# Graph network kernel: twelve TensorE columns in every fourth conv chunk, node products 128 rows deep, and an earlier copy of the second turned lot

## The edit

Three things. The conv loops take 12 columns on TensorE, and so 14 on GpSimd, in each fourth chunk; the loops over chunks are written out over four chunks instead of two, and in front of a chunk with more gathers its indices are written after the second sum instead of the first. ScalarE's copy of the second turned lot moves from behind the first two zones' one-hots into the middle of them, between the Abs and the Relu pass. The node products' operands are filled up with zeros from 81 to 128 rows, and in layers two and three they wait for h alone and no longer for its splitting as well.

```diff
-TP_CONV, TP_MAX = 11, 12
-TP_KEYS = max(TP_CONV, TP_MAX)
-TH = -(-TP_CONV // 2)
-LOTS = ((0, TH), (TH, TP_CONV))
+TP_CONV, TP_MAX = ((11, 11), (11, 12)), ((12, 12), (12, 12))
+TP_KEYS = max(sum(TP_CONV + TP_MAX, ()))
+TH = 6
+LOTS = {tp: ((0, TH), (TH, tp)) for tp in sum(TP_CONV, ())}
...
-        conv_w = sb("conv_w", [GB * D + 1, GB * CW])
-        lin_w = sb("lin_w", [GB * D + 1, 2, GB * D])
+        conv_w = sb("conv_w", [P, GB * CW])
+        lin_w = sb("lin_w", [P, 2, GB * D])
...
-        hs = slots(sb, "hs", [P, GB * D + 1])
-        hT = slots(sb, "hT", [GB * D + 1, P])
+        hs = slots(sb, "hs", [P, P])
+        hT = slots(sb, "hT", [P, P])
...
-                e.memset(hs[s][:, :], 1.0).then_inc(s_init.sem, 1)
+                e.memset(hs[s][:, 0:GB * D + 1], 1.0).then_inc(s_init.sem, 1)
+                e.memset(hs[s][:, GB * D + 1:P], 0.0).then_inc(s_init.sem, 1)
...
-            v_ready = s_v.n
+            v_ready = s_v.n if h_ready is None else h_ready
...
-                    e.copy(hT[s][:, :], pT[s][0:GB * D + 1, 0:P]).then_inc(s_hT[s].sem, 1)
+                    e.copy(hT[s][:, :], pT[s][:, 0:P]).then_inc(s_hT[s].sem, 1)
...
-                e.transpose(pT[s][0:GB * D + 1, 0:P], hs[s][:, :], ident[:, :]).then_inc(s_tr[s].sem, 1)
+                e.transpose(pT[s][:, 0:P], hs[s][:, :], ident[:, :]).then_inc(s_tr[s].sem, 1)
...
-                with e.Fori(0, iters) as i:
-                    for s in range(SLOTS):
-                        gate(e, "pool", s_idx[s], i + (b_idx[s] + 1))
-                        for t in range(steps):
+                with e.Fori(0, iters // len(steps)) as k:
+                    for q, s in itertools.product(range(len(steps)), range(SLOTS)):
+                        gate(e, "pool", s_idx[s], k * len(steps) + (q + b_idx[s] + 1))
+                        for t in range(steps[q][s]):
...
+            between()
             gate(e, "act", s_abs, at + 2)
...
-                if c3 is not None:
-
-                    gate(e, "act", s_gath, number(c1) * tp + (tp + b_gath))
-                    hots_begin(e, keyed, *c3, b_abs, tp)
-                act_turn(e, c1, 1)
-                if c3 is not None:
-                    hots_end(e, *c3, b_abs, tp)
+                if c3 is None:
+                    act_turn(e, c1, 1)
+                else:
+
+                    gate(e, "act", s_gath, picked(c1) + (far_of(c1) + b_gath))
+                    hots_begin(e, keyed, turn(c3), c3[2], b_abs, far_of(c3),
+                               lambda: act_turn(e, c1, 1))
+                    hots_end(e, turn(c3), c3[2], b_abs, far_of(c3))
...
-                    pool_columns_read()
+                    wider = c2 is not None and near_of(c2) > near
+                    if not wider:
+                        pool_columns_read()
                     next_picks(4)
                     lot_product(e, c, 1)
                     next_picks(5)
 
                     gate(e, "dve", s_multiplied, n * 2 + (b_mul + 2))
-                    m_tp = total(tg, T)
+                    m_tp = total(near, T)
                     need(m_tp)
+                    if wider:
+                        pool_columns_read()
...
+            h_ready = s_v.n if layer else None
             v_parts = parts_of_h()
...
-            table_product((s_w, s_w.n) if layer else (s_x, NODE_ALL))
+            table_product((s_w, s_w.n) if layer else (s_x, NODE_ALL), h_ready)
...
-    def diagonal(n, blocks, width, bias):
+    def diagonal(n, blocks, width, bias, deep=P):
 
-        out = np.zeros((n * D + 1, n * width), np.float32)
+        out = np.zeros((deep, n * width), np.float32)
```

More of the change, by code:

```diff
@@ L1 @@
+import itertools
 import numpy as np
@@ L30 @@
 PER_BANK = 512 // CW
-TP_CONV, TP_MAX = 11, 12
-TP_KEYS = max(TP_CONV, TP_MAX)
-TH = -(-TP_CONV // 2)
-LOTS = ((0, TH), (TH, TP_CONV))
+TP_CONV, TP_MAX = ((11, 11), (11, 12)), ((12, 12), (12, 12))
+TP_KEYS = max(sum(TP_CONV + TP_MAX, ()))
+TH = 6
+LOTS = {tp: ((0, TH), (TH, tp)) for tp in sum(TP_CONV, ())}
 PAIR = 2
-PIECES = [[(k, min(PAIR, b - a - k)) for k in range(0, b - a, PAIR)] for a, b in LOTS]
+PIECES = {tp: [[(k, min(PAIR, b - a - k)) for k in range(0, b - a, PAIR)] for a, b in lots] for tp, lots in LOTS.items()}
 TILES = 3
@@ L54 @@
 assert EPAD >= E and E > (P - 1) * STREAM and GROUPS * GB == NB and GROUPS % SLOTS == 0
-assert CHUNKS % SLOTS == 0 and CHUNKS <= P and LANES * NB == N and DIGITS == 3 and NEAR <= 2 * ZONES * ZONES
-assert all(len(p) == TILES for p in PIECES) and TH == PAIR * TILES and LOT + PAIR * ROW <= 512 and TP_MAX * D <= 2 * LOT and TP_CONV >= HEAD + 7 and PE_EDGES <= NB * D
+assert CHUNKS % (2 * SLOTS) == 0 and CHUNKS <= P and LANES * NB == N and DIGITS == 3 and NEAR <= 2 * ZONES * ZONES
+assert all(len(p) == TILES for lots in PIECES.values() for p in lots) and TH == PAIR * TILES and LOT + PAIR * ROW <= 512 and TP_KEYS * D <= 2 * LOT and min(sum(TP_CONV, ())) >= HEAD + 7 and PE_EDGES <= NB * D
 assert W0 * W1 * W2 == EPAD and LOOKS * LOOK == NB and W0 <= P and GB * (W1 + 1) <= 512
@@ L138, in build @@
         attr1 = [attr_pair[:, s * T:(s + 1) * T] for s in range(SLOTS)]
-        pe_attr = slots(sb, "pe_attr", [P, TP_CONV, FB])
+        pe_attr = slots(sb, "pe_attr", [P, TP_KEYS, FB])
         msg_flat = sb("msg", [P, 448])
@@ L278, in tt @@
             return e.tensor_tensor(out, a, b, op)
[L280 removed]
+        INIT_ALL = 2 + 5 * SLOTS
         def vector_start(e):
             for s in range(SLOTS):
[L285 removed]
+                e.memset(hs[s][:, 0:GB * D + 1], 1.0).then_inc(s_init.sem, 1)
+                e.memset(hs[s][:, GB * D + 1:P], 0.0).then_inc(s_init.sem, 1)
                 e.memset(scan[s][:, :, :], 0.0).then_inc(s_init.sem, 1)
@@ L419, in publish_h, with node_product @@
             on("vector")(lambda e: e.memset(sink[:, :], 0.0).then_inc(s_v.sem, 1))
-        def node_product(weights, width, evacuate, wait_weights=None):
-            v_ready = s_v.n
+        def node_product(weights, width, evacuate, wait_weights=None, h_ready=None):
+            v_ready = s_v.n if h_ready is None else h_ready
             b = {k: [c.n for c in cs] for k, cs in
@@ L489, in node_product, with table_product @@
                     bump(c, it)
-        def table_product(wait_weights):
+        def table_product(wait_weights, h_ready):
             def evacuate(pieces, it, b):
@@ L523, in evacuate @@
                 bump(s_tab)
-            node_product(conv_w, CW, evacuate, wait_weights)
+            node_product(conv_w, CW, evacuate, wait_weights, h_ready)
         def residual_product(weights):
@@ L578, in node_gather @@
             on("scalar")(act)
-            got = pool_gather(name, table, width, GB, iters, ready)
+            got = pool_gather(name, table, width, [[GB] * SLOTS], iters, ready)
             def vec_pair(e, i, last):
@@ L602, in load_keys, with hot_zones @@
                         ).then_inc(keyed.sem, 16)
-        def hot_zones(e, n, s, zones, b_abs, tp):
+        def hot_zones(e, n, s, zones, b_abs, tp, between=lambda: None):
             at = n * (2 * ZONES) + (b_abs + zones[0] * 2)
@@ L616, in hot_zones, with hots_begin @@
                              scale=hot_line[:, 0:1]).then_inc(s_abs.sem, 1)
-        def hots_begin(e, keyed, i, s, b_abs, tp):
+        def hots_begin(e, keyed, i, s, b_abs, tp, between=lambda: None):
             gate(e, "act", keyed, i * (16 * KEY_LOADS) + 16 * KEY_LOADS)
-            hot_zones(e, i * SLOTS + s, s, (0, 1), b_abs, tp)
+            hot_zones(e, i * SLOTS + s, s, (0, 1), b_abs, tp, between)
         def hots_end(e, i, s, b_abs, tp):
@@ L652, in act @@
                 for s in range(SLOTS):
-                    hots_begin(e, keyed, 0, s, b_abs, tp)
-                    hots_end(e, 0, s, b_abs, tp)
+                    hots_begin(e, keyed, 0, s, b_abs, tp[0][s])
+                    hots_end(e, 0, s, b_abs, tp[0][s])
             on("scalar")(act)
@@ L658, in edges @@
             tp = TP_MAX if is_max else TP_CONV
-            tg = T - tp
+            tg = [[T - k for k in pair] for pair in tp]
             iters = CHUNKS // SLOTS
-            first, last = (0, 0), (iters - 1, 1)
+            rounds = iters // 2
+            first, last = (0, 0, 0), (rounds - 1, 1, 1)
             b_free, b_run, b_hotk = ([c.n for c in cs] for cs in (s_free, s_run, s_hotk))
@@ L669, in edges, with turn, later, near_of @@
             stored = sem(f"s_stored_{name}")
-            def after(c):
-                i, s = c
-                return (i, 1) if s == 0 else (i + 1, 0)
-            def number(c):
-                return c[0] * SLOTS + c[1]
+            def turn(c):
+                return c[0] * 2 + c[1]
+            def later(c):
+                k, q, s = c
+                return (k, 1, s) if q == 0 else (k + 1, 0, s)
+            def number(c):
+                return turn(c) * SLOTS + c[2]
+            def near_of(c):
+                return tg[c[1]][c[2]]
+            def far_of(c):
```

(123 more changed lines are left out.)

## The computation

```python
src, dst = (edge_index[0], edge_index[1])
h = x
for i in range(N_LAYERS - 1):
    h = _nnconv(h, src, dst, edge_attr, edge_w[i], edge_b[i], root_w[i], root_b[i])
    h = _batchnorm(h, bn_gamma[i], bn_beta[i])
    h = jax.nn.relu(h)
h = _nnconv(h, src, dst, edge_attr, edge_w[-1], edge_b[-1], root_w[-1], root_b[-1])
h = jax.nn.relu(h)
return h @ pred_w + pred_b
...
# _nnconv
W = (edge_attr @ ew + eb).reshape(edge_attr.shape[0], x.shape[1], rw.shape[1])
xj = x[src]
msg = jnp.einsum('ei,eio->eo', xj, W)
agg = jax.ops.segment_sum(msg, dst, num_segments=x.shape[0])
return agg + x @ rw + rb
...
# second network
msg = inputs[src] * timestamp
h = jax.ops.segment_max(msg, dst, num_segments=inputs.shape[0])
return h @ W.T + b
```

## Baseline

| | before |
|---|---|
| median of 3 runs | 10159.39 us (10157.96 to 10162.6) |
| profiled execution, its own time | 10159.95 us |
| its span | 10158.1 us |
| PE / PEld busy | 92% / 83% |
| VectorE (DVE) busy | 68% |
| ScalarE (ACT) busy | 68% |
| GpSimd (POOL) busy | 73% |
| chain that ended last | GpSimd 59%, issue 25%, PE 6%, VectorE 5%, DMA 4% |

### Its profile

One profiled execution on the slowest core, in us unless ns is written; L12 is line 12 of the kernel. 1 busy time (PEld: TensorE's weight loads), 2 busy tenths in 40 slices (PEclk: granted clock), 3 DMA queues, 4 the chain that ended last, 5 costly groups with the idle time before them and its releaser, 6 DMA issues.

```text
span 10158.1 us, 163619 instructions
## 1 busy us (share of the span) xinstructions
PE 9315.3 (92%) x50524; PEld 8444.1 (83%) x50524; DVE 6895.9 (68%) x11382; ACT 6942.0 (68%) x6857; POOL 7432.1 (73%) x7820
## 2 busy tenths in 40 slices
PE   6999999998599999999859999999984999999994
PEld 5888888887488888888738888888874999999994
DVE  7787777876487878778737878787772544444442
ACT  3777777775377777777537777777753887777772
POOL 6777777777477777777747777777776777777776
PEclk9999999999699999999969999999996999999996
DMA  4333333333233333333323333333331111111111
GB/s 113 95 98 98 98 95 97 97 99 80 60 98 98 98 95 98 98 98 97 84 57 98 97 95 98 97 99 95 97 87 22 41 41 41 41 41 41 41 42 20
DMA packets 373770, 808.05 MB, mean 80 GB/s; under 512 B 151095, under 2 KB 211552, under 8 KB 373479
## 3 DMA queue, kind: packets, MB, share of 16 engines
q0 software_dynamic: 250112, 432.57, 20.2%
q1 hardware_dynamic: 123623, 375.06, 11.6%
HBM read 676.14 MB, written 130.92 MB: 79 GB/s over the span
## 4 chain that ended last, share of the span: by engine, by line
POOL 59%; issue 25%; PE 6%; DVE 5%; DMA 4%; ACT 1%; POOLq 0%; DVEq 0%; SPq 0%; ACTq 0%
POOL gathered L555 59%; PE pY L730 4%; DMA gathered<-conv_table,idx 3%; DVE msg L947 3%; PE pY L472 2%; DMA gathered<-max_table,idx 1%; DVE idx L988 0%; DVE xe L865 0%; ACT hot_key L615 0%; ACT apart L610 0%; DVEq L242 0%; POOLq L551 0%; PE pT L461 0%; DVE tmp L278 0%; DVE rank L1058 0%
## 5 line engine op out<-in xcount | busy, mean ns | idle before, releaser
L730 PE MATMUL pY<-part,hot_key 128*128 128x400 f32 x44640 | 8611.1, 349 | 148.1 <-DVE xe L865 107.1
L730 PEld LDWEIGHTS pY<-part,hot_key 128*128 128x128 f32 x44640 | 7984.2, 188 | 716.7 <-DVE xe L865 501.4
L555 POOL DMA_INDIRECT gathered<-conv_table,idx x5580 | 5269.2, 944 | 1883.1 <-issue 1667.7
L865 DVE TENSOR_REDUCE xe<-pY 128x16 f32<-128x400 f32 x5580 | 3053.6, 566 | 1085.7 <-PE pY L730 1085.7
L610 ACT ACTIVATE apart<-key_pair,zone_lane 128x1408 f16<-128x1408 f16 (+1 forms) x1984 | 2859.6, 1489 | 437.0 <-DMA key_pair<-key_rows 222.5
L615 ACT ACTIVATE hot_key<-apart,hot_line 128x1408 fp32r<-128x1408 f16 (+1 forms) x1984 | 3048.1, 1584 | 33.2
L555 POOL DMA_INDIRECT gathered<-max_table,idx x1736 | 1672.6, 963 | 601.6 <-issue 536.9
L947 DVE TENSOR_REDUCE msg<-gathered 128x240 f32<-128x2160 f32 x744 | 1559.8, 2096 | 0.2
L278 DVE TENSOR_TENSOR gathered<-gathered,pT 128x1920 f32<-128x1920 f32 x372 | 801.5, 2154 | 902.9 <-DMA gathered<-conv_table,idx 902.9
L802 ACT COPY xeT<-pT 96x128 f32<-96x128 f32 x744 | 187.7, 252 | 1478.2 <-PE pT L742 1478.2
L832 ACT COPY run_pair<-rows 128x416 f32<-128x416 f32 x496 | 492.2, 992 | 469.7 <-DVE rows L972 456.6
(11 more groups left out here) (136 smaller groups left out, 2113.9 us busy)
## 6 DMA issues: line engine op xcount, KB each, us to landing
key_pair<-key_rows SPq DMA_DIRECT2D x248, 672.0 KB
scanned<-run_pair SPq DMA_DIRECT2D x248, 416.0 KB, 2.5
gathered<-conv_table,idx POOLq DMA_INDIRECT x5580
attr_pair<-in_attr SPq DMA_DIRECT2D x186, 208.0 KB, 2.5
gathered<-max_table,idx POOLq DMA_INDIRECT x1736
key_pair<-key_rows SPq DMA_DIRECT2D x248, 78.0 KB
conv_table<-gathered SPq DMA_DIRECT2D x36, 360.0 KB, 2.3
conv_table<-rows SPq DMA_DIRECT2D x24, 360.0 KB, 2.3
```

The source lines that it names most:

```text
L555: e.indirect_dma_start(out=G[s][:, t, 0:width], out_offset=None, in_=table[:, :], in_offset=bass.IndirectOffsetOnAxis(ap=idx[s][:, t:t + 1 ...
L730: ins = e.matmul(pG[bank], hot_key[s][:, z, at:at + P], part[:, z * NEAR:(z + 1) * NEAR, :], start=(z == 0 and k == 0), stop=(z == ZONES - ...
L865: e.tensor_reduce(xe[s][:, at:at + D], pG[j % BANKS].rearrange("p (r d) -> p d r", d=D), AX.X, ALU.max).then_inc(s_pick.sem, 1)
```

## On the chip

Run time went down by 1.8%.

The changed kernel takes 9975.55 us (median of 8 runs, 9973.07 to 9976.75) where the kernel before took 10160.04 us beside it. The ratio is 0.9818, 95% interval 0.9807 to 0.9828: 184.5 us or 1.8% faster. The forecast was 10043 us with a range from 10010 to 10085.

A forecast was written before the change was run, and what follows sets the result against it. It took GpSimd's back-to-back gathers to bound the conv loops, TensorE barely under them. Nearly all of 116 us, less 5 to 10 us for coupling, plus 10 us from the node products, led to 10043 us, range 10010 to 10085.

The forecast's parts named there:

- GpSimd's back-to-back gathers set the pace of the conv loops: Conv loops: GpSimd sets the pace at 18.70 us per chunk; 93 fewer gathers at 1.247 us save 116 us.
- coupling: Conv loops: 5 to 10 us taken off the 116 us expected from fewer gathers.
- TensorE would fit under GpSimd by a bare margin: Conv loops: TensorE's mean chunk, 18.70 - 0.8 + 0.36 = 18.26 us, stays 0.13 us under GpSimd's 18.39 us.
- a harmless wait of ScalarE's: Conv loops: ScalarE, which waited 3.8 us per chunk for the first turned lot, can spare about 1 us for the second.
- the same number of columns; I give 10 us: Node products: 240 of about 0.87 us; deeper contraction keeps the column count, 10 us for quicker weight load and earlier start.
- a quicker weight load and the earlier start: Node products: faster weight loading and starting beside the splitting of h, together credited with 10 us.

## Looking back

### Why the prediction was wrong in size and right in direction

Main cause of the measured 184.5 us, in two parts. 119 us come from the conv loops: with eleven TensorE columns in every chunk put back, the kernel took 10094.1 us against 9975.6 us. 60 us come from TensorE's clock in the node products (the products that fill each layer's table): with these 81 rows deep again it took 10035.7 us, and in layers two and three the granted clock was 0.50 throughout them instead of rising to 1.00. Some 6 us are left by this count. The earlier start accounts for them: in the kernel with 81 rows, which has the earlier start but not the depth, the node stages of layers two and three are 3.6 and 3.9 us shorter than before the change.

- **That GpSimd's back-to-back gathers set the pace of the conv loops, and that 93 of them at 1.247 us are worth 116 us: right.** The loops fell by 39.7, 39.3 and 39.0 us against a forecast 38.6 us each. Nothing was lost to coupling, where 5 to 10 us had been taken off.
- **That TensorE would fit under GpSimd by a bare margin: right.** Its loads' waits for VectorE's picks fell from 65.7 us to 9.6 us in a window of 1000 us, and it now has 71% of the chain that ended last. GpSimd still issues without a gap, 802 gathers in the window. Both are full.
- **The moved copy of the second turned lot, judged a harmless wait of ScalarE's: its worth was missed.** The forecast looked only at what ScalarE would lose by waiting for the second turn. With the copy behind the Relu pass again the kernel took 10061.0 us, 85.5 us more. Before the change that order cost nearly nothing: with eleven columns and the moved copy, the first loop was 1.0 us shorter than before. So 119 us need both edits; without the move only about 33 us of them would have come. What the late copy does is seen on two engines: TensorE waits for it 0.22 us more in each chunk (83 us), and GpSimd's gathers, which still stand without a gap, are busy 79.9 us longer, as much as the loops are longer.
- **The node products, "the same number of columns; I give 10 us": the term that failed.** The time of these products was taken as fixed, and only a quicker weight load and the earlier start were credited. The weight load was no quicker at the same clock (0.34 us at either depth), the earlier start gave 7.5 us, and the clock, which the sum did not have, gave 60 us. Stage by stage against the kernel with 81 rows: 5.3 us up to the first layer's first gather, 26.3 and 26.0 us in the node stages of layers two and three, and the rest in small parts. From first to last product layer two fell from 56.4 us to 30.4 us. The page before already showed what to ask: its clock digits drop to 6 where the node stages lie, and two windows around the second layer's (2500 to 2600 us and 2600 to 2750 us) had a granted clock of 0.52 and 0.60. A stage at half clock has up to half of its TensorE time to give back, and that belonged in the range.
- **Why the depth lifts the clock** can be told only as far as the runs go. With 81 rows TensorE was busy 55.35 us of 56.00 in layer three's stage and stayed at 0.50, 1.2 GHz; with 128 rows, the added ones all zeros, layer two's products began at 0.50 and ran at 1.00, 2.4 GHz, from about the third group on. Widening only the products gave the whole effect (9975.0 us). The Trainium skill, "TensorE: Matmul & The Clock Gate", section "What's actually happening", ties the two levels to how busy TensorE has been. The two levels agree with this trace; busy time as the profile counts it does not explain it, since the slow stage was busy 99% of its time. Other depths between 81 and 128 were not tried, and the cause inside the chip stays open.
- **The range** (10010 to 10085) was built around the loops and took in only small errors of them. Without the clock's part the kernel took 10035.7 us, inside it and 7 us under the forecast, which had taken off up to 10 us for a coupling that did not come.

### What to carry to other kernels

Look at the granted clock of every stage in which TensorE is on the path, not at its busy share alone: a stage that is busy throughout at 0.50 may be run at 1.00 by filling the contraction up to 128 rows with zeros, which costs no columns. When work is moved onto an engine that thereby becomes full, the order of small steps on its path can begin to matter: the same copy was worth 1 us a loop beside eleven columns and 85.5 us in all beside twelve. So judge such an edit together with the one that fills the engine, and look at the durations of the other engines' instructions too, not at waits alone.

### What the runs showed of the hardware that was not expected

Zero rows are not free of effect: at half clock the products of a group took 2.87 us with 81 rows and with 128, yet only the deeper ones brought the clock up.

A gather that GpSimd starts while VectorE's scan is running takes longer. With the copy behind the Relu pass, 1000 us (3000 to 4000) hold 23 gathers that start inside a scan, and 18 of them took more than 1.0 us where the median is 0.944 us; no other gather of the window did. These cost 10.5 us. From the timeline of that kernel, VectorE and GpSimd:

```profile
3072.69 1.01 DVE L1003 TENSOR_TENSOR_SCAN rows<-flags,msg 128x416 f32<-128x416 bf16 x1
3072.75 1.71 POOL L555 DMA_INDIRECT gathered<-conv_table,idx  x1 [0.30 <-issue]
```

The scan ends at 3073.70 and the gather at 3074.46, 0.76 us later. All 18 end 0.75 to 0.76 us behind their scan (the gather of 3054.89 ran 1.32 us, behind a scan that ended at 3055.46). They had 0.28 us or more of the scan left when they started; the five that were not longer had at most 0.21 us left. In the same window of the kernel before, 6 gathers start inside a scan, with at most 0.07 us of it left, and none is long; in the changed kernel 15 do, 14 of them with at most 0.20 us left and not long, and one with 0.47 us left that took 1.22 us. The Trainium skill, "SBUF — State Buffer", section "SBUF: two separate sides", says that a VectorE operation with two inputs in SBUF and a GpSimd operation that reads SBUF exclude each other for the whole instruction, and that the one that starts first wins. The scan reads flags and msg, and where it started first the trace agrees. Where the gather started first the trace shows no wait: all 55 scans of the changed kernel's window start inside a running gather, and none took over 1.03 us, where the median is 1.015 us.

Over the whole run the kernel with the late copy has 153 conv gathers of more than 1.0 us, all started inside a scan, against 1 in the changed kernel, and its conv gathers were busy 5259.3 us against 5179.4 us. The edit moved the scans against the gathers; whether TensorE's waits for the copy did so was not told apart.
